# The second norm's mean and variance earlier in the fill of an attention pipeline, and three window sums without a fold on GpSimd

## The chip, the cores and the metric

The kernel runs on one core of one Trainium2 chip, in float32 (some matmuls in the float32r format). The metric is the device time of one execution in microseconds. "The time" below is that; the span is the stretch from the first to the last instruction in the profile.

## The reference

```python
# x: 64 x 64 features x 375 frames, padded to 376 = 47 windows of 8
scores  = einsum('bwkf,of->bwko', xp, w) + b
weights = softmax(scores, axis=2)             # over the 8 frames of a window
h = sum(xp * weights, axis=2)                 # 64 x 47 x 64

xn = layernorm(h)                             # over the 64 features
q, k = einsum(xn, Q), einsum(xn, K)           # 8 heads, rank 32
attn = softmax(q @ k.T / 8)                   # 47 x 47 for each sample and head
h = h + einsum('bhtd,hde->bte', attn @ xn, VO)

H = gelu(layernorm(h) @ W1 + b1)              # 256 wide
probs = softmax(H @ Wg + bg); e = argmax(probs)
h = h + probs[e] * (H @ Wd[e] + bd[e])        # one of 8 experts per token
```

## The kernel before

The 64 samples are laid out as 32 pairs: one sample of a pair on partitions 0 to 63 (its features), the other on 64 to 127. `hT` holds the pooled tokens, 32 pairs x 47 tokens. There are no loops at run time and no scheduler. Each engine has a block in which its instructions are written in their order, and semaphores tie the engines together. Below, TensorE is PE in the rows, VectorE DVE, ScalarE ACT, GpSimd POOL and SyncE SP.

**Pooling** goes by rounds n of two pairs (16 rounds). In rounds 0 to 7 TensorE spreads the window weights over the features into PSUM (`early_round`), and VectorE and GpSimd multiply one pair each. From round 8 on the weights come back from memory by DMA into `wb` (three buffers, `spread_by_dma` on SyncE, which waits for the product three rounds back), and GpSimd multiplies both pairs: `product(n)`, 128 x 752. VectorE then sums each window's 8 values into `hT`: `window_sum(n)`. For the rounds in `FOLDED` GpSimd first adds the second half of each window to the first (`fold(n)`), so that VectorE has 376 columns to read and not 752. `PRODUCTS` says behind which normalisation of the attention loop a product stands on GpSimd; `SUMS` and `SUMS_AHEAD` say in which step VectorE takes a sum.

**The norms** go by quarters q of the tokens (8 pairs, 376 columns). `centre(n)` on TensorE subtracts the mean over features by one matmul, `spread(n)` on ScalarE squares, `variance(n)` on TensorE averages the squares, `inverse_root(n)` on ScalarE is Ln and Exp, `scale(n)` on VectorE multiplies into `XQ`, and `exchanged(n)`/`swapped(n)` (TensorE/ScalarE) make a copy with the halves exchanged. `idle_work` is matmuls on zeros whose result nobody reads.

**Attention** has 16 steps k, four to a quarter. A step is: `flip_x(k)` (two transposes) and `make_g(k)` (scores' right factor) on TensorE; `evac_g(k)` on ScalarE (two copies of 504 columns out of PSUM banks 0 and 1, which the next step's flips need free); `scores(k)` on TensorE; `max_sub(k)` on VectorE (a maximum, then the subtraction into `Ex`); `exp(k)` on ScalarE; `row_sum(k)` on VectorE (sum, then reciprocal `rrec`); `normalise(k)` on GpSimd; `transpose_p(k)` on TensorE, `evac_t(k)` on ScalarE, `context(k)` on TensorE, `evac_c(k)` on ScalarE, `project(k)` on TensorE and `residual(k)` on VectorE. The first steps are written out by hand (the fill), then a loop over i runs the full pipeline: in turn i GpSimd has `normalise(i - 1)`, TensorE `transpose_p(i - 3)`, `flip_x(i + 1)`, `make_g(i + 1)`, `context(i - 3)`, `scores(i)` and `project(i - 4)`. `scores(i)` waits for `max_sub(i - 1)`, since both use PSUM banks 2 and 3. `centre(2)` waits for `window_sum(11)`.

After the 16 steps the feed-forward part follows (from about 120 us), on TensorE for the most part: `block_of` (line 1115) multiplies by all experts' weights, and VectorE picks the chosen one (lines 840 and 843).

Lines named in the rows: 953 is `make_g`, 944 `flip_x`, 922 `centre`, 934 `variance`, 966 `scores`, 980 `transpose_p`, 885 `idle_work`; 496 `evac_g`, 475 the squares of `spread`, 501 `exp`, 507 `evac_t`; 719 `scale`, 726 and 728 `max_sub`, 736 `row_sum`, 688 `window_sum`; 360 `product`, 370 `fold`, 375 `normalise`.

Of the kernel before, what the change touches and what calls it, by code (L numbers as in the profile page):

```python
# [13 lines left out]
def audio_tower_kernel(nc, x, tok_w, tok_b, Q, K, VO, W1, b1, Wg, bg, Wd, bd, out):  # L14
# [29 lines left out]
    NROUND = NPAIR // 2  # L44
# [1 line left out]
    EARLY = 8  # L46
    NWB = 3

    FOLDED = (6, 7, 8, 9, 10, 11)

    GROUPS = [(0, 2), (8, 6)]

    with ExitStack() as ctx:
# [111 lines left out]
        def psLN(n):  # L165
            return bank[:, 0 if n == 0 else 7 if n < NQ + 2 else 4, 0:LNW]
# [44 lines left out]
        def after(eng, s, v):  # L211

            if v > 0:
                eng.wait_ge(s, v)
# [11 lines left out]
            return pair, g, i // 4, i % 4  # L226


        PRODUCTS = {1: [9, 10], 2: [11], 3: [12], 4: [13], 5: [14], 6: [15]}

        SUMS_AHEAD = {8: [15]}
        SUMS = {4: [11], 5: [12], 6: [13], 7: [14]}
# [11 lines left out]
        def live(k):  # L244
            return 0 <= k < NSTEP
# [88 lines left out]
        def _(pool):  # L334
# [30 lines left out]
            def fold(n):  # L365
                if n < EARLY:
                    pool.wait_ge(s_prod, n + 1)
                pool.wait_ge(s_prodp, n + 1)
                v = prod[:, n % 4].rearrange("p j (w k) -> p (j w) k", k=WIN)
                pool.tensor_tensor(v[:, :, 0:WIN // 2], v[:, :, 0:WIN // 2], v[:, :, WIN // 2:WIN], ALU.add).then_inc(s_fold, 1)  # L370

            def normalise(k):
                pool.wait_ge(s_rec, k + 1)
                v = Ex[k % 4][:, :, :, :, 0:NW].rearrange("p h g c u -> p (h g c) u")
                pool.tensor_tensor(v, v, rrec[k % 2][:, :].unsqueeze(2).to_broadcast([P, 16, NW]), ALU.mult).then_inc(s_pn, 1)  # L375
# [40 lines left out]
            for i in range(LAST + 1):  # L416
                if live(i - 1):
                    normalise(i - 1)
                for n in PRODUCTS.get(i, []):
                    product(n)  # L420
                    if n in FOLDED:
                        fold(n)
                if i == WEIGHTS_AT:
                    fine_weights()
                if i in SPLIT_AT:
                    split_tokens(SPLIT_AT[i])
                if i in MEAN_AT and i > 10:
                    split_squares(MEAN_AT[i])
# [18 lines left out]
        def _(act):  # L447
# [24 lines left out]
            def spread(n):  # L472
                if n < 3:
                    act.wait_ge(s_mean, n + 1)
                    nc.scalar.activation(sq[:, :], psLN(n), ACT.Square).then_inc(s_sq, 1)
                    if n == 2:

                        nc.scalar.copy(cen[:, :], psLN(n)).then_inc(s_cen, 1)
                else:
                    act.wait_ge(s_cen, n - 1)  # L480
                    if n >= NQ:

                        after(act, s_var, n if n > NQ else 0)
                        nc.scalar.activation(sq_coarse[:, :], cen[:, :], ACT.Square).then_inc(s_sqc, 1)
                    nc.scalar.activation(sq[:, :], cen[:, :], ACT.Square).then_inc(s_sq, 1)

            def inverse_root(n):
                act.wait_ge(s_var, n + 1)
                link(act, nc.scalar.activation(sq[:, :], psVar(n), ACT.Ln, bias=eps[:, 0:1]), s_ln, n + 1)
                nc.scalar.activation(rstd[:, :], sq[:, :], ACT.Exp, scale=-0.5).then_inc(s_rstd, 1)  # L490

            def evac_g(k):
                after(act, s_c, k - 3)
                for a in range(2):
                    act.wait_ge(s_g, k * 2 + (a + 1))
                    nc.scalar.copy(GX[k % 4][:, a * GX_COLS:(a + 1) * GX_COLS], psG[:, a, 0:GX_COLS]).then_inc(s_gev, 1)  # L496

            def exp(k):
                act.wait_ge(s_sub, k + 1)
                v = Ex[k % 4][:, :, :, :, 0:NW].rearrange("p h g c u -> p (h g c) u")  # L500
                nc.scalar.activation(v, v, ACT.Exp, scale=float(F) ** -0.5).then_inc(s_exp, 1)  # L501
# [57 lines left out]
            evac_g(1)  # L559
            exp(0)  # L560
            evac_g(2)
            evac_g(3)
            spread(1)
            inverse_root(1)
            exp(1)
            evac_t(0)
            swapped(1)
            exp(2)
# [60 lines left out]
        def _(dve):  # L629
# [50 lines left out]
            def window_sum(n):  # L680
                if n < EARLY:
                    dve.wait_ge(s_prod, n + 1)
                dve.wait_ge(s_prodp, n + 1)
                v = prod[:, n % 4].rearrange("p j (w k) -> p j w k", k=WIN)
                if n in FOLDED:
                    dve.wait_ge(s_fold, FOLDED.index(n) + 1)
                    v = v[:, :, :, 0:WIN // 2]
                nc.vector.tensor_reduce(hT[:, 2 * n:2 * n + 2, :], v, AX.X, ALU.add).then_inc(s_pool, 1)
# [19 lines left out]
            def scale(n):  # L708
                dve.wait_ge(s_rstd, n + 1)
                q = n % NQ  # L710
                if n < 2:
                    dve.wait_ge(s_mean, n + 1)
                    c = psLN(n).rearrange("p (r t) -> p r t", t=NW)
                else:
                    dve.wait_ge(s_cen, n - 1)
                    c = cen[:, :].rearrange("p (r t) -> p r t", t=NW)
                v = rstd[:, :].rearrange("p (r t) -> p r t", t=NW)
                if n < NQ:
                    nc.vector.tensor_tensor(XQ[:, q, :, 0, 0:NW], c, v, ALU.mult).then_inc(s_xn, 1)
                else:  # L720
                    nc.vector.tensor_tensor(xn2[:, q * QP:(q + 1) * QP, :], c, v, ALU.mult).then_inc(s_xn2, 1)

            def max_sub(k):
                dve.wait_ge(s_s, k * 2 + 2)
                sS = psS.rearrange("p h (g u) -> p h g u", u=NW)
                link(dve, nc.vector.tensor_reduce(rmax[:, :].rearrange("p (h g) -> p h g", h=2), sS, AX.X, ALU.max), s_max, k + 1)  # L726
                after(dve, s_t, 2 * (k - 3))
                nc.vector.tensor_tensor(Ex[k % 4][:, :, :, :, 0:NW].rearrange("p h g c u -> p h (g c) u"), sS,  # L728
                                        rmax[:, :].rearrange("p (h g) -> p h g", h=2).unsqueeze(3).to_broadcast([P, 2, 8, NW]),
                                        ALU.subtract).then_inc(s_sub, 1)  # L730

            def row_sum(k):
                dve.wait_ge(s_exp, k + 1)
                after(dve, s_rec, k)
                v = Ex[k % 4][:, :, :, :, 0:NW].rearrange("p h g c u -> p (h g c) u")
                link(dve, nc.vector.tensor_reduce(rsum[:, :], v, AX.X, ALU.add), s_sum, k + 1)  # L736
                after(dve, s_pn, k - 1)
                nc.vector.reciprocal(rrec[k % 2][:, :], rsum[:, :]).then_inc(s_rec, 1)  # L738
# [30 lines left out]
            max_sub(1)  # L769
            row_sum(0)  # L770
            window_sum(8)
            scale(1)
            max_sub(2)
            row_sum(1)
            max_sub(3)
            window_sum(9)
            row_sum(2)
            window_sum(10)
            for i in range(4, NSTEP + 1):
                if i in MEAN_AT:  # L780
# [88 lines left out]
        def _(pe):  # L869
# [12 lines left out]
            def idle_work(n, where=0):  # L882

                for _ in range(n):
                    mm(bank[:, where, 0:T], warm[:, 0:P], warm[:, :], start=True, stop=True)  # L885
# [50 lines left out]
            def flip_x(k):  # L936
                q, r0 = k // QS, 2 * (k % QS)
                if k % QS == 0:
                    pe.wait_ge(s_xn, q + 1)
                    pe.wait_ge(s_swap[q], 32)  # L940
                after(pe, s_gev, 2 * k)
                for r in range(2):

                    nc.tensor.transpose(psG[:, r, GW:GX_COLS],
                                        XQ[:, q, r0 + r, :, :].rearrange("p s t -> p (s t)"), ident[:, :])

            def make_g(k):
                q, r0 = k // QS, 2 * (k % QS)
                for c2 in range(2):
                    for a in range(2):  # L950
                        c = 2 * a + c2
                        for h2 in range(2):
                            last = mm(psG[h2 * F:h2 * F + F, a, c2 * G4:(c2 + 1) * G4],  # L953
                                      qk[a * F:a * F + F, c * P + h2 * F:c * P + h2 * F + F],
                                      XQ[a * F:a * F + F, q, r0:r0 + 2, :, 0:NW].rearrange("p r s t -> p (r s) t"), start=True, stop=True)
                        if c2 == 1:
                            last.then_inc(s_g, 1)
# [105 lines left out]
            scores(1)  # L1063
            flip_x(2)
            make_g(2)
            flip_x(3)
            make_g(3)
            centre(1)
            idle_work(1, 4)
            variance(1)  # L1070
            scores(2)
            idle_work(2, 4)
# [154 lines left out]
```

## Time and profile before

| | |
|---|---|
| median of 3 timed runs | 180.24 us (179.75 to 184.07) |
| the profiled execution's own time | 179.55 us |
| its span | 177.7 us |
| busy: TensorE matmuls / VectorE / ScalarE / GpSimd | 158.3 / 125.7 / 100.8 / 85.6 us |
| granted clock of TensorE, mean | 0.995 |

The durations in the rows are those of the profiled execution. Its time is 1.85 us longer than its span: what lies around the instructions. The fill of the attention pipeline lies between 31 and 50 us, the full loop between 50 and 112 us.

### The profile page before, as it was taken

The numbers are of one execution on the slowest core, as the hardware profiler recorded it, in microseconds if no ns is written. First come the engines' busy times: TensorE is split into PE (matmuls) and PEld (weight loads), VectorE is DVE, ScalarE is ACT, GpSimd is POOL, SyncE is SP. The second block draws the span as 40 slices with busy tenths as digits, with TensorE's granted clock in tenths as the row PEclk, the third lists the DMA queues.
The fourth block names the chain that finished last, engine by engine and source line by source line (L and its number), as shares of the span: only waits on it lengthen the run. The fifth ranks groups of instructions, "written<-read, shape, count | busy, mean of one in ns | idle before, by whom it ended". The sixth has DMA issues, their size and how long they took to land.

```text
span 177.7 us, 4774 instructions
## 1 busy us (share of the span) xinstructions
PE 158.3 (89%) x1912; PEld 109.8 (62%) x1912; DVE 125.7 (71%) x240; ACT 100.8 (57%) x179; POOL 85.6 (48%) x90
## 2 busy tenths in 40 slices
PE   7596997949999999999969899998999999999970
PEld 4261242524678678777858677766768677767750
DVE  2426836794888889997647768638767977977893
ACT  2003214664777888797868797685482792771200
POOL 6400904788999955334944653642190450421400
PEclk9999999999999999999999999999999999999997
DMA  0999990093223200000000000000000100100101
GB/s 15 305 350 378 379 186 0 12 240 111 89 90 95 84 4 4 0 4 4 0 4 4 0 2 4 6 4 0 0 19 6 22 12 9 22 16 12 24 16 27
DMA packets 14543, 11.36 MB, mean 64 GB/s; under 512 B 8217, under 2 KB 14521, under 8 KB 14521
## 3 DMA queue, kind: packets, MB, share of 16 engines
q1 hardware_dynamic: 12723, 10.67, 20.2%
q10 hardware_dynamic: 1797, 0.39, 1.1%
q8 instruction: 15, 0.25, 0.7%
q14 instruction: 8, 0.06, 0.1%
HBM read 10.23 MB, written 0.82 MB: 62 GB/s over the span
## 4 chain that ended last, share of the span: by engine, by line
PE 65%; DVE 12%; issue 6%; POOL 6%; ACT 5%; DMA 4%; SPq 1%; POOLq 0%; DVEq 0%; ACTq 0%
PE bank L1115 16%; PE bank L980 5%; PE bank L953 5%; PE bank L992 5%; PE bank L1003 5%; PE bank L966 4%; DMA x_sb<-in_x_dram 4%; PE bank L1017 3%; POOL Ex L375 3%; PE bank L877 3%; PE bank L890 3%; PE bank L885 2%; DVE ysel L843 2%; ACT GXall L496 2%; DVE x_sb L840 2%
## 5 line engine op out<-in xcount | busy, mean ns | idle before, releaser
L375 POOL TENSOR_TENSOR Ex<-Ex,rrec 128x752 f32<-128x752 f32 x16 | 23.2, 1449 | 25.7 <-DVE rrec L738 25.7
L436 POOL TENSOR_TENSOR h_fine<-x_sb,h_coarse 128x752 fp32r<-128x752 f32 x8 | 14.4, 1806 | 28.4 <-DVE gates_sq L832 20.8
L840 DVE TENSOR_TENSOR x_sb<-bank,gates_sq 128x512 f32<-128x512 f32 x24 | 16.5, 687 | 8.4 <-PE bank L1115 8.3
L1115 PE MATMUL bank<-wd_coarse,h_coarse 128*128 128x512 f32 x48 | 20.6, 429 | 0.0
L496 ACT COPY GXall<-bank 128x504 f32<-128x504 f32 x32 | 17.1, 589 | 4.8 <-PE bank L953 4.8
L736 DVE TENSOR_REDUCE rsum<-Ex 128x16 f32<-128x752 f32 x16 | 14.9, 933 | 6.9 <-ACT Ex L501 6.8
L1115 PE MATMUL bank<-wd_coarse,h_fine 128*128 128x512 f32 x48 | 18.9, 394 | 0.0
L1115 PE MATMUL bank<-wd_fine,h_coarse 128*128 128x512 f32 x48 | 18.9, 394 | 0.0
L843 DVE TENSOR_REDUCE ysel<-x_sb 128x64 f32<-128x512 f32 x24 | 16.5, 686 | 0.8
L726 DVE TENSOR_REDUCE rmax<-bank 128x16 f32<-128x752 f32 x16 | 14.7, 922 | 2.1 <-PE bank L966 2.1
L980 PE MATMUL bank<-ident,Ex 111*128 111x111 f32 x128 | 15.5, 264 | 0.5 <-DVE C L700 0.3
L728 DVE TENSOR_TENSOR Ex<-bank,rmax 128x752 f32<-128x752 f32 x16 | 15.1, 941 | 0.5
L885 PE MATMUL bank<-warm 128*128 128x376 f32 x32 | 13.8, 562 | 1.3 <-DVE warm L630 1.3
L966 PE MATMUL bank<-GXall,XQ 64*64 64x188 f32 x256 | 13.3, 321 | 1.8 <-DVE Ex L728 1.4
L1003 PEld LDWEIGHTS bank<-C,VOg 128*64 128x64 f32 x256 | 10.9, 135 | 6.4 <-issue 2.8
L360 POOL TENSOR_TENSOR prod<-x_sb,wb 128x752 f32<-128x752 f32 x8 | 14.5, 1818 | 0.6 <-DMA wb<-wrows 0.6
L1003 PE MATMUL bank<-C,VOg 128*64 128x94 f32 x256 | 13.9, 249 | 0.8 <-DVE C L700 0.8
L363 POOL TENSOR_TENSOR prod<-x_sb,wbc 128x376 f32<-128x376 f32 x8 | 7.8, 1003 | 14.1 <-ACT wbc L465 14.1
L980 PEld LDWEIGHTS bank<-ident,Ex 111*128 111x128 f32 x128 | 12.4, 141 | 2.9 <-issue 1.1
L507 ACT COPY PT<-bank 128x376 f32<-128x376 f32 x28 | 11.9, 479 | 4.0 <-PE bank L980 4.0
L501 ACT ACTIVATE Ex<-Ex 128x752 f32<-128x752 f32 x16 | 13.4, 840 | 0.8 <-DVE Ex L728 0.8
L953 PE MATMUL bank<-XQ,qk 64*64 64x188 f32 x256 | 13.9, 332 | 0.0
(122 smaller groups left out, 305.4 us busy)
## 6 DMA issues: line engine op xcount, KB each, us to landing
x_sb<-in_x_dram SPq DMA_DIRECT2D x8, 750.0 KB, 11.8
wb<-wrows SPq DMA_DIRECT2D x16, 188.0 KB, 3.5
out_dram<-osb SPq DMA_DIRECT2D x23, 23.5 KB
wd_sb<-in_L_ffn_Wd_dram SPq DMA_DIRECT2D x2, 256.0 KB
k_sb<-in_L_attn_K_dram ACTq DMA_DIRECT2D x2, 64.0 KB, 4.9
VOg<-in_L_attn_VO_dram ACTq DMA_DIRECT2D x4, 32.0 KB, 6.7
w_sb<-in_L_ffn_W_dram SPq DMA_DIRECT2D x2, 64.0 KB
out_dram<-osb SPq DMA_DIRECT2D x7, 3.2 KB
```

What stands on the lines that cost most here:

```text
L375: pool.tensor_tensor(v, v, rrec[k % 2][:, :].unsqueeze(2).to_broadcast([P, 16, NW]), ALU.mult).then_inc(s_pn, 1)
L496: nc.scalar.copy(GX[k % 4][:, a * GX_COLS:(a + 1) * GX_COLS], psG[:, a, 0:GX_COLS]).then_inc(s_gev, 1)
L728: nc.vector.tensor_tensor(Ex[k % 4][:, :, :, :, 0:NW].rearrange("p h g c u -> p h (g c) u"), sS, rmax[:, :].rearrange("p (h g) -> p h g", ...
L736: link(dve, nc.vector.tensor_reduce(rsum[:, :], v, AX.X, ALU.add), s_sum, k + 1)
L840: link(dve, nc.vector.tensor_tensor(z[:, j % 2, :, :], psY[j].rearrange("p (c e) -> p c e", e=E), gate[:, 2 * j + b2, :].unsqueeze(1).to_b ...
L843: nc.vector.tensor_reduce(ysel[:, j, :], z[:, j % 2, :, :], AX.X, ALU.add).then_inc(s_ys, 1)
L885: mm(bank[:, where, 0:T], warm[:, 0:P], warm[:, :], start=True, stop=True)
L953: last = mm(psG[h2 * F:h2 * F + F, a, c2 * G4:(c2 + 1) * G4], qk[a * F:a * F + F, c * P + h2 * F:c * P + h2 * F + F], XQ[a * F:a * F + F, ...
L966: last = mm(psS[half * F:half * F + F, h2, b2 * G4:(b2 + 1) * G4], XQ[h2 * F:h2 * F + F, q, r0 + r, b2 ^ h2, :], g_cols(GX[k % 4], h2, b2, ...
L980: last = nc.tensor.transpose(psT[:, g, y * P:y * P + TOP], Ex[k % 4][0:TOP, h2, g, 2 * cc:2 * cc + 2, :].rearrange("p c u -> p (c u)"), id ...
L1003: last = mm(psO(k)[b2 * F:b2 * F + F, :], VOg[:, cp, cc, :], C[k % 2][:, cp, b2, :, cc, :], start=(cp + cc == 0), stop=(cp + cc == 2))
L1115: last = mm(psY[j], h[t % 2][:, c, t0:t0 + P], w[:, c, :], start=(c == 0 and i == 0), stop=(c == HCH - 1 and i == 2))
```

## The change

1. TensorE: `centre(1)` and one warming matmul stand between `make_g(2)` and `flip_x(3)`, and no longer behind `make_g(3)`.
2. ScalarE: `spread(1)` (squares), `exp(1)` and `inverse_root(1)` stand in that order ahead of `evac_g(3)`; before, `evac_g(3)` came first and `exp(1)` last.
3. VectorE: `row_sum(1)` stands ahead of `scale(1)`, where it stood behind `max_sub(2)`; `row_sum(2)` stands ahead of `window_sum(9)`.
4. GpSimd: rounds 9, 10 and 11 are no longer folded (VectorE's sums of them read 752 columns), and each normalisation from the first on is followed by one product, where rounds 9 and 10 both stood behind the first. Product 15 thereby goes from turn 6 to turn 7.

```diff
--- before.py
+++ after.py
@@ -46,7 +46,7 @@
     EARLY = 8
     NWB = 3
 
-    FOLDED = (6, 7, 8, 9, 10, 11)
+    FOLDED = (6, 7, 8)
 
     GROUPS = [(0, 2), (8, 6)]
 
@@ -226,7 +226,7 @@
             return pair, g, i // 4, i % 4
 
 
-        PRODUCTS = {1: [9, 10], 2: [11], 3: [12], 4: [13], 5: [14], 6: [15]}
+        PRODUCTS = {n - 8: [n] for n in range(9, NROUND)}
 
         SUMS_AHEAD = {8: [15]}
         SUMS = {4: [11], 5: [12], 6: [13], 7: [14]}
@@ -418,8 +418,6 @@
                     normalise(i - 1)
                 for n in PRODUCTS.get(i, []):
                     product(n)
-                    if n in FOLDED:
-                        fold(n)
                 if i == WEIGHTS_AT:
                     fine_weights()
                 if i in SPLIT_AT:
@@ -559,10 +557,10 @@
             evac_g(1)
             exp(0)
             evac_g(2)
+            spread(1)
+            exp(1)
+            inverse_root(1)
             evac_g(3)
-            spread(1)
-            inverse_root(1)
-            exp(1)
             evac_t(0)
             swapped(1)
             exp(2)
@@ -769,12 +767,12 @@
             max_sub(1)
             row_sum(0)
             window_sum(8)
+            row_sum(1)
             scale(1)
             max_sub(2)
-            row_sum(1)
             max_sub(3)
+            row_sum(2)
             window_sum(9)
-            row_sum(2)
             window_sum(10)
             for i in range(4, NSTEP + 1):
                 if i in MEAN_AT:
@@ -1063,10 +1061,10 @@
             scores(1)
             flip_x(2)
             make_g(2)
+            centre(1)
+            idle_work(1, 4)
             flip_x(3)
             make_g(3)
-            centre(1)
-            idle_work(1, 4)
             variance(1)
             scores(2)
             idle_work(2, 4)
```

On TensorE, in the fill, before (from `scores(1)` on; `bank` is PSUM, `warm` the zeros of `idle_work`):

```order
L966 MATMUL bank<-GXall,XQ 64x188 x8
L944 MATMUL bank<-ident,XQ 128x128 x2
L953 MATMUL bank<-XQ,qk 64x188 x8
L944 MATMUL bank<-ident,XQ 128x128 x2
L953 MATMUL bank<-XQ,qk 64x188 x8
L922 MATMUL bank<-hT,center64 128x376
L885 MATMUL bank<-warm 128x376
L934 MATMUL bank<-sq,mean64 128x376
L966 MATMUL bank<-GXall,XQ 64x188 x8
```

and now:

```order
L964 MATMUL bank<-GXall,XQ 64x188 x8
L942 MATMUL bank<-ident,XQ 128x128 x2
L951 MATMUL bank<-XQ,qk 64x188 x8
L920 MATMUL bank<-hT,center64 128x376
L883 MATMUL bank<-warm 128x376
L942 MATMUL bank<-ident,XQ 128x128 x2
L951 MATMUL bank<-XQ,qk 64x188 x8
L932 MATMUL bank<-sq,mean64 128x376
L964 MATMUL bank<-GXall,XQ 64x188 x8
```

`centre(1)` (`hT,center64`) and its warming matmul have moved ahead of the fourth step's flips and G product; the rest keeps its order. The lines of the changed kernel are two lower.

On ScalarE, from `exp(0)` (`Ex0`) on, before (`GXall` is what `evac_g` writes, `rstd` the root):

```order
L501 ACTIVATE Ex0<-Ex0 128x16x47
L496 COPY GXall<-bank 128x504 x4
L475 ACTIVATE sq<-bank 128x376
L489 ACTIVATE sq<-bank,eps 128x376
L490 ACTIVATE rstd<-sq 128x376
L501 ACTIVATE Ex1<-Ex1 128x16x47
L507 COPY PT0<-bank 128x376 x2
L470 COPY XQ<-bank 128x8x47
```

and now:

```order
L499 ACTIVATE Ex0<-Ex0 128x16x47
L494 COPY GXall<-bank 128x504 x2
L473 ACTIVATE sq<-bank 128x376
L499 ACTIVATE Ex1<-Ex1 128x16x47
L487 ACTIVATE sq<-bank,eps 128x376
L488 ACTIVATE rstd<-sq 128x376
L494 COPY GXall<-bank 128x504 x2
L505 COPY PT0<-bank 128x376 x2
```

Of the four copies that stood in a row, the two of `evac_g(3)` are now behind the Ln and Exp of the root, and `exp(1)` (`Ex1`) stands between the squares and the Ln.

On GpSimd, from the fold of round 8 on, before (`wb1`, `wb2`, `wb0` are the weights of rounds 9, 10 and 11):

```order
L370 TENSOR_TENSOR prod<-prod 128x94x4
L375 TENSOR_TENSOR Ex0<-Ex0,rrec0 128x16x47
L360 TENSOR_TENSOR prod<-x_sb,wb1 128x752
L370 TENSOR_TENSOR prod<-prod 128x94x4
L360 TENSOR_TENSOR prod<-x_sb,wb2 128x752
L370 TENSOR_TENSOR prod<-prod 128x94x4
L375 TENSOR_TENSOR Ex1<-Ex1,rrec1 128x16x47
L360 TENSOR_TENSOR prod<-x_sb,wb0 128x752
L370 TENSOR_TENSOR prod<-prod 128x94x4
L375 TENSOR_TENSOR Ex2<-Ex2,rrec0 128x16x47
```

and now:

```order
L370 TENSOR_TENSOR prod<-prod 128x94x4
L375 TENSOR_TENSOR Ex0<-Ex0,rrec0 128x16x47
L360 TENSOR_TENSOR prod<-x_sb,wb1 128x752
L375 TENSOR_TENSOR Ex1<-Ex1,rrec1 128x16x47
L360 TENSOR_TENSOR prod<-x_sb,wb2 128x752
L375 TENSOR_TENSOR Ex2<-Ex2,rrec0 128x16x47
L360 TENSOR_TENSOR prod<-x_sb,wb0 128x752
```

Between `normalise(0)` (`Ex0`) and `normalise(1)` (`Ex1`) four instructions stood, and now one.

## Rows read from the trace of the kernel before

**Rows 1.** Windows: length, busy us of each engine, granted clock, DMA share, GB/s.

```profile
42.00:47.00 5.00, 4.93 (x34) 2.78 (x33) 1.88 (x3) 3.18 (x8) 4.92 (x4) 1.00 0.30 98
60.00:82.00 22.00, 22.00 (x442) 17.44 (x440) 18.73 (x30) 18.18 (x35) 10.18 (x7) 1.00 0.01 2
82.00:108.00 26.00, 22.99 (x457) 18.29 (x451) 18.00 (x31) 20.74 (x40) 14.99 (x13) 1.00 0.01 3
```

**Rows 2.** Chain that ended last, 37 to 54 us: start, us, what.

```profile
41.49 1.06 ACT GXall L496 x2
42.55 0.40 ACT sq L475
```

**Rows 3.** Timeline, 38 to 51 us: start, us, engine, line, operation, idle before.

```profile
38.21 0.87 PE L953 MATMUL bank<-XQ,qk 64*64 64x188 f32 x16
...
38.55 0.93 DVE L726 TENSOR_REDUCE rmax<-bank 128x16 f32<-128x752 f32 x1
39.11 1.06 ACT L496 COPY GXall<-bank 128x504 f32<-128x504 f32 x2 [1.35 <-PE bank L953]
...
40.22 0.44 PE L944 MATMUL bank<-ident,XQ 128*128 128x128 f32 x2 [1.15 <-ACT GXall L496]
...
40.59 0.87 PE L953 MATMUL bank<-XQ,qk 64*64 64x188 f32 x16
...
41.39 0.90 PE L922 MATMUL bank<-hT,center 128*128 128x376 f32 x2
...
42.12 0.80 PE L885 MATMUL bank<-warm 128*128 128x376 f32 x2
42.43 0.50 ACT L475 ACTIVATE sq<-bank 128x376 f32<-128x376 f32 x1
...
42.99 0.90 PE L934 MATMUL bank<-sq,mean 128*128 128x376 f32 x2
...
44.95 0.82 ACT L501 ACTIVATE Ex<-Ex 128x752 f32<-128x752 f32 x1
...
45.08 0.55 DVE L719 TENSOR_TENSOR XQ<-bank,rstd 128x376 f32<-128x376 f32 x1 [3.09 <-ACT rstd L490]
...
46.57 0.85 ACT L507 COPY PT<-bank 128x376 f32<-128x376 f32 x2 [0.80 <-PE bank L980]
...
47.60 0.87 PE L966 MATMUL bank<-GXall,XQ 64*64 64x188 f32 x16
...
50.24 0.77 PEld L980 LDWEIGHTS bank<-ident,Ex 111*128 111x128 f32 x8 [0.30 <-POOL Ex L375]
```

**Rows 4.** Groups by line and form, 34 to 82 us: count, busy us, mean ns.

```profile
L360 POOL TENSOR_TENSOR prod<-x_sb,wb 128x752 f32<-128x752 f32 x8 | 14.5, 1818 | 0.6 <-DMA wb<-wrows 0.6
...
L370 POOL TENSOR_TENSOR prod<-prod 128x376 f32<-128x376 f32 x6 | 5.9, 987 | 0.3
...
L688 DVE TENSOR_REDUCE hT<-prod 128x94 f32<-128x752 f32 x6 | 5.5, 918 | 0.0
...
L688 DVE TENSOR_REDUCE hT<-prod 128x94 f32<-128x376 f32 x6 | 3.0, 518 | 0.0
```

**Rows 5.** Timeline, 52 to 58 us, VectorE's idle times and fifth step's scores.

```profile
52.95 0.94 DVE L736 TENSOR_REDUCE rsum<-Ex 128x16 f32<-128x752 f32 x1 [0.49 <-ACT Ex L501]
...
55.09 0.94 DVE L728 TENSOR_TENSOR Ex<-bank,rmax 128x752 f32<-128x752 f32 x1
...
57.38 0.82 PE L966 MATMUL bank<-GXall,XQ 64*64 64x188 f32 x16
57.39 0.94 DVE L736 TENSOR_REDUCE rsum<-Ex 128x16 f32<-128x752 f32 x1 [0.75 <-ACT Ex L501]
```

**Rows 6.** Timeline, 68 to 73 us, sixth normalisation and last window sum.

```profile
68.86 1.45 POOL L375 TENSOR_TENSOR Ex<-Ex,rrec 128x752 f32<-128x752 f32 x1 [1.03 <-DVE rrec L738]
...
72.86 0.88 DVE L688 TENSOR_REDUCE hT<-prod 128x94 f32<-128x752 f32 x1
```

**Rows 7.** Instructions of line 885: ns min/median/max.

```profile
L885 PE MATMUL bank<-warm x32: 479/479/994, 1.3 to 45.7; 128*128 128x376 f32 x32
```

## The prediction

> **What bounds the kernel now.** I read the busy time of each engine by stretch first, to see where TensorE is full and where it waits. From 60 to 82 us it is busy 22.00 us of 22, and from 82 to 108 us 22.99 of 26 [rows 1]. So a step of the attention loop costs what its matmuls cost, and earlier work on another engine shortens nothing there; what can be gained is in the fill of the pipeline, before the loop is full. The chain of waits for that fill comes next [rows 2]. It goes through ScalarE's copies of the fourth step's product (`evac_g(3)`, to 42.55), then through `spread(1)` (the squares of the second norm) and into `variance(1)` on TensorE at 42.99. The timeline shows how these are tied together [rows 3]. The reader is to see four things there.
>
> - `make_g(2)` starts at 38.21 and `flip_x(3)` only at 40.22: the row shows 1.15 us of idle time on TensorE, until `evac_g(2)` on ScalarE ends at 39.11 + 1.06 = 40.17.
> - `centre(1)` starts at 41.39, after `make_g(3)`, though its last input (`window_sum(7)`) has long been there: VectorE starts `max_sub(1)`, which stands behind it in its order, at 38.55.
> - The squares can't start with it: ScalarE is in `evac_g(3)`. They start at 42.43, and the variance at 42.99.
> - From the variance a chain leads to `scores(3)` at 47.60: the variance, Ln and root on ScalarE, `scale(1)` on VectorE at 45.08 (which had been idle for 3.09 us, since 41.99), `max_sub(2)`, and `scores(3)`. That is 47.60 - 42.99 = 4.61 us.
>
> From `scores(3)` on the critical work is that of the full loop. Between 82 and 108 us TensorE has waits again, but for work of the same steps (the fourth norm and the split of the tokens on GpSimd), which starts earlier when the step does.
>
> **The move of the centre.** In the changed order TensorE does `centre(1)` and one warming matmul behind `make_g(2)`. The last input is there: `window_sum(7)` ends before 38.7. What follows a G product starts 0.80 us after it (`make_g(3)` at 40.59, `centre(1)` at 41.39), so `centre(1)` starts at 38.21 + 0.80 = 39.01, the warming one 0.73 us later (41.39 to 42.12) at 39.74, and `flip_x(3)` another 0.73 later at 40.47. Before, it was at 40.22. The two matmuls cost 1.46 us and 1.21 of it lies in the idle time: 0.25 us is paid [rows 3]. `make_g(3)` follows 0.37 us later (40.22 to 40.59) at 40.84, and `variance(1)` at 40.84 + 0.80 = 41.64.
>
> ScalarE must have the squares by then. `evac_g(2)` ends at 40.17; the squares start there (the centre ends about 39.9) and the variance could follow 0.56 us later (42.43 to 42.99), at 40.7. That is before 41.64, so TensorE's own order decides. The variance starts 42.99 - 41.64 = 1.35 us earlier.
>
> **What the chain behind it does.** The 4.61 us from variance to `scores(3)` is four operations in a row. Each must be free of new work in front:
>
> - ScalarE: `exp(1)` now stands between squares and Ln. It takes 0.82 us, from about 40.6 to 41.4; Ln can't start before the variance ends, 41.64 + 0.90 = 42.54. Hidden, with 1.1 us to spare.
> - VectorE: `row_sum(1)` now stands ahead of `scale(1)`. VectorE is free for it at 41.99; the row sum takes 0.94 and the reciprocal of its 16 columns, by estimate, a few tenths, so both end near 43.2 and at the latest by 43.4. `scale(1)` can start at 45.08 - 1.35 = 43.73. Hidden, with 0.3 to 0.5 us to spare. This is what used to stand behind `max_sub(2)` on VectorE, so `max_sub(3)` loses that predecessor.
> - ScalarE again: `evac_g(3)` goes behind the root. The root ends where `scale(1)` starts, at 43.73; the two copies take 1.06 and end at 44.79. `scores(3)` wants them at 46.25, and `evac_t(0)`, behind them, can start at 46.57 - 1.35 = 45.22. 0.43 us to spare.
>
> So `scores(3)` starts at 41.64 + 4.61 = 46.25, which is 1.35 us earlier.
>
> **GpSimd.** The next place where the gain could be lost is `transpose_p(1)`, whose first weight load starts at 50.24 after a wait for `normalise(1)`, which therefore ended at about 50.2 [rows 3]. With the old order on GpSimd the gain would end here. Between the first two normalisations it runs two products and two folds, 2 x 1.82 + 2 x 0.99 = 5.6 us. Now one product stands there: fold 9, product 10 and fold 10 go, 0.99 + 1.82 + 0.99 = 3.80 us [rows 4], and the reciprocal that it needs is there at 43.2, so `normalise(1)` ends at about 46.4, where `transpose_p(1)` is wanted at 50.24 - 1.35 = 48.9. After that one product and one normalisation, 1.82 + 1.45 = 3.3 us, stand in a step of the loop, which takes over 4 us (`window_sum(15)` of one step at 72.86, `normalise(6)` of the step before it at 68.86). The removed folds (3 x 0.99 us) are worth nothing by themselves beyond that.
>
> **VectorE pays for the folds.** Sums 9, 10 and 11 read 752 columns and not 376: 0.92 for 0.52 us, 0.40 each [rows 4]. Sums 9 and 10 add 0.80 us between `max_sub(3)` and `row_sum(3)`, where VectorE was idle for 0.49 us (it waited for `exp(3)`), so `row_sum(3)` and `max_sub(4)` slip by 0.31 against the shifted schedule. `max_sub(4)` ended at 55.09 + 0.94 = 56.03, and `scores(5)`, which waits for it, starts at 57.38: 1.35 us to spare, 1.04 left. Sum 11 adds 0.40 more behind it, 0.71 in all, against 0.75 us of idle time before `row_sum(4)` [rows 5]. All three are hidden, the last one barely.
>
> **The last products.** Product 15 moves to the turn after `normalise(6)`. That starts 1.35 earlier, at 67.51, ends at 68.96; the product ends at 70.8. `window_sum(15)`, which stands ahead of `max_sub(8)`, wants it at 72.86 - 1.35 = 71.51 [rows 6]. 0.7 us to spare, and as much again before `scores(9)` would wait. SyncE's reloads of the weight rows wait for the product three rounds back. Each product now has a turn of its own, so a reload has two whole turns, over 8 us, before its rows are read, and nothing else that is wanted stands behind it on SyncE until the outputs. No order of matmuls changes behind 47 us.
>
> **Sum.** From variance on: +0.25 us paid at `flip_x(3)` is in the 41.64, so the whole effect is -1.35 us, carried unchanged through a loop in which TensorE is the bound. Against the profiled execution's 179.55 us that gives 178.20. The median of the three timed runs is 180.24, 0.4% above the profiled one; against it the forecast is -0.75%, and within the 2% that a measurement of this kernel can about tell from no change. Bounds of the unknown: the gain can't exceed 42.99 - 40.7 = 2.3 us (the variance as soon as its squares are there), and the nearest rows for a loss are the three longer sums, 1.2 us, if all of it is on the path.
>
> **Rivals.**
>
> *VectorE becomes the bound and the gain is given back there.* For it: by the row sums, maxima and subtractions VectorE is busy 18.73 of 22 us in the full loop, and its margin in the steps 4 and 5 is the one worked out above, 0.04 us at the least. If the three longer sums are on the path, it is -1.35 + 1.2: 179.4 us. Against it: what follows in order is `scores(5)`, with 1.04 us to spare. The Trainium skill (VectorE: DVE Perf Modes, Rules for kernel authors) speaks for this rival: `tensor_reduce` runs at the basic rate only, is the slowest operation of the engine, and should be restructured on a hot path, whereas the change gives it more to read. By that rule the time would be this rival's; the rows at 0.92 and 0.52 us agree with the rate, and whether the path is hot is what the idle times decide.
>
> *ScalarE's queue holds the step.* `evac_g(3)` now stands in front of `evac_t(0)`, `swapped(1)` and `exp(2)`. If the root comes 0.45 us later than worked out, every further delay shifts `flip_x(4)`; with the whole 1.06 us of the two copies on the path, 178.2 + 1.06 = 179.3 us.
>
> *TensorE runs slower in the fill.* The warming matmul moves from before the variance to before `flip_x(3)`. If the granted clock fell between 41.4 and 47, matmuls there would take about twice as long; the slowest warming matmul of this trace took 994 ns, the usual one 479 [rows 7]. With only the variance and `scores(3)` of them on the path that is 0.90 + 0.87 = 1.8 us, with all that TensorE does from 42 to 47 us it is 4.9, so 180.0 to 183.1, say 181.5 us, slower than before. It decides as soon as the granted clock of that stretch is well under 1. Against it: it is 1.00 in every one of those stretches [rows 1], and the change closes the longest gap there and opens none.
>
> **How the numbers follow.** Forecast 0.68; VectorE gives it back 0.14; ScalarE's queue 0.10; slower clock 0.04; a gain larger than worked out (the variance nearer to its squares, to 177.3) 0.04. Range: 177.4 to 180.1, which takes in the two rivals that give back the gain and the offset of the timed median. Faster by over 2% would take 3.6 us, more than the bound of 2.3: 0.03. Slower by over 2%: the clock rival at its upper end, 0.03. The rest is 0.94.
>
> **What the changed profile would show.** Right: `centre(1)` at about 39.0, `flip_x(3)` at 40.5, the variance at 41.6 to 41.7, `scores(3)` at 46.2 to 46.3, `transpose_p(1)` at 48.9 with no wait for GpSimd, and every later row of TensorE 1.3 to 1.4 us earlier. Wrong: a wait of TensorE for `Ex` of VectorE after 50 us, a wait of VectorE at `window_sum(15)`, a wait for `evac_t(0)`, or a granted clock under 1 before 60 us. The forecast falls if the shift of TensorE's rows isn't the same at 47, 60 and 82 us.

## The result and the profile after

| | before | changed |
|---|---|---|
| lowest time | 179.46 us (20 runs) | 177.71 us (20 runs) |
| median | 180.30 us | 177.92 us |
| profiled execution, time / span | 179.55 / 177.7 us | 177.80 / 176.0 us |

The ratio of the two kernels is 0.9861, with a 95% interval of 0.9824 to 0.9898; the lowest times stand at 0.990. The forecast was 0.9925 (178.20 to 179.55 us). In some executions of nearly every kernel TensorE's mean granted clock is lower and the time up to 5 us longer; the traces of such executions show the clock falling for a few us in the first 40 us, ahead of what the change touches, so below kernels are compared by their lowest times and by distances within one trace.

The changed kernel is faster by 1.75 us in the profiled pair, 1.35 of which were forecast. The windows first, each 1.5 us earlier than its like in [rows 1] (length, busy us of TensorE, its weight loads, VectorE, ScalarE and GpSimd, granted clock, DMA share, GB/s):

```profile
40.50:45.50 5.00, 5.00 (x50) 3.13 (x49) 4.43 (x8) 3.30 (x8) 4.51 (x4) 1.00 0.28 85
58.50:80.50 22.00, 22.00 (x442) 17.45 (x440) 18.72 (x30) 18.17 (x35) 11.28 (x8) 1.00 0.06 17
```

The full loop is unchanged, 22.00 us busy of 22, and behind it (80.5 to 106.5 us) it is 22.98 of 26. The stretch 1.5 us ahead of the first of [rows 1] is now full on TensorE, 5.00 of 5, with a granted clock of 1.00. The timeline of the fill, to be held against [rows 3] (start, us, engine, line two lower than before, operation, idle before):

```profile
39.01 0.90 PE L920 MATMUL bank<-hT,center 128*128 128x376 f32 x2
...
39.75 0.80 PE L883 MATMUL bank<-warm 128*128 128x376 f32 x2
...
40.38 0.38 PE L942 MATMUL bank<-ident,XQ 128*128 128x128 f32 x2
...
40.69 0.87 PE L951 MATMUL bank<-XQ,qk 64*64 64x188 f32 x16
...
41.49 0.90 PE L932 MATMUL bank<-sq,mean 128*128 128x376 f32 x2
...
43.45 1.04 ACT L494 COPY GXall<-bank 128x504 f32<-128x504 f32 x2
43.58 0.55 DVE L717 TENSOR_TENSOR XQ<-bank,rstd 128x376 f32<-128x376 f32 x1 [0.46 <-ACT rstd L488]
...
44.83 1.47 POOL L375 TENSOR_TENSOR Ex<-Ex,rrec 128x752 f32<-128x752 f32 x1
...
46.10 0.87 PE L964 MATMUL bank<-GXall,XQ 64*64 64x188 f32 x16
...
48.72 0.98 PE L978 MATMUL bank<-ident,Ex 111*128 111x111 f32 x8
```

`centre(1)` stands at 39.01 where it stood at 41.39, `flip_x(3)` at 40.38 (before 40.22), the variance at 41.49 (before 42.99), `scale(1)` at 43.58 (45.08), `scores(3)` at 46.10 (47.60): 4.61 us after the variance, as before. `normalise(1)` ends at 46.30, and `transpose_p(1)` starts at 48.72 with no wait. From there to the last quarter of the feed-forward part every row of TensorE is 1.50 us earlier.

Another 0.22 us appears only in the tail, on VectorE. Before, ahead of the first multiply of the last quarter:

```profile
163.98 0.40 PE L1115 MATMUL bank<-wd_coarse,h_fine 128*128 128x512 f32 x1
...
165.33 0.21 DVE L832 TENSOR_TENSOR gates_sq<-lmask,lrec 128x48 f32<-128x48 f32 x1
...
165.79 0.69 DVE L840 TENSOR_TENSOR x_sb<-bank,gates_sq 128x512 f32<-128x512 f32 x1 [0.25 <-PE bank L1115]
```

and after:

```profile
163.82 0.21 DVE L830 TENSOR_TENSOR gates_sq<-lmask,lrec 128x48 f32<-128x48 f32 x1
...
164.07 0.69 DVE L838 TENSOR_TENSOR x_sb<-bank,gates_sq 128x512 f32<-128x512 f32 x1
```

The gates are written at 165.33 and 163.82, 1.51 us apart; before, the multiply starts 0.46 us after the gates do, and now 0.25 us. The profile names TensorE's product as what it waited for, but the last of the six matmuls of the block that it reads starts at 163.98 and is done at 164.38, 1.4 us earlier, so that can't be it.

The chain of waits of the changed kernel no longer runs over ScalarE's copies and squares ahead of the variance [rows 2]:

```profile
41.56 0.83 PE bank L932 x2
...
43.19 1.46 PE bank L883 x4
...
46.06 0.04 issue
46.10 0.87 PE bank L964 x16
```

Without a gap from the variance (41.56) over `scores(2)`, two warming matmuls, the transposes and the exchange it reaches `scores(3)`: from the variance on it is TensorE's own order, and not Ln, root and VectorE as the prediction has it. That is not new. The chain of the kernel before, behind the variance at 42.99, runs over the same matmuls:

```profile
44.69 1.46 PE bank L885 x4
...
47.56 0.04 issue
```

The other path, over VectorE, ends at nearly the same moment. Its last piece in the changed kernel is `max_sub(2)`:

```profile
45.01 0.94 DVE L726 TENSOR_TENSOR Ex<-bank,rmax 128x752 f32<-128x752 f32 x1
```

It ends at 45.95, and `scores(3)` starts 0.15 us later, in the kernel before as well (47.45 and 47.60). So two paths of almost one length lead from the variance to `scores(3)`, in both kernels.

### The profile page after: what moved, and what is told of

The parts are those of the page before. It is cut to its first block, busy times and chain, and to the rows that moved or that the text cites. A ratio compares the mean times of both kernels' runs of the same rounds, so it can differ in the third digit from the quotient of the medians.

```text
span 176.0 us, 4768 instructions
## 1 busy us (share of the span) xinstructions
PE 158.1 (90%) x1912; PEld 109.9 (62%) x1912; DVE 127.3 (72%) x240; ACT 100.8 (57%) x179; POOL 82.8 (47%) x87
## 4 chain that ended last, share of the span: by engine, by line
PE 64%; DVE 14%; issue 6%; POOL 6%; DMA 4%; ACT 3%; SPq 1%; POOLq 0%; DVEq 0%; ACTq 0%
PE bank L1113 14%; PE bank L978 5%; PE bank L951 5%; PE bank L990 5%; PE bank L1001 5%; PE bank L964 4%; DMA x_sb<-in_x_dram 4%; PE bank L1015 3%; POOL Ex L375 3%; PE bank L875 3%; PE bank L883 3%; DVE ysel L841 3%; DVE x_sb L838 3%; PE bank L888 3%; PE bank L942 2%
```

## The experiments

Each kernel is named by its label. At their lowest the kernel before is at 179.46 us and the changed kernel at 177.71.

### Which half of the change carries it

`e1_norm_only`: the kernel before with the new order of the norm, GpSimd as it was.

```diff
-            flip_x(3)
-            make_g(3)
             centre(1)
             idle_work(1, 4)
+            flip_x(3)
+            make_g(3)
             variance(1)
...
-            evac_g(3)
             spread(1)
+            exp(1)
             inverse_root(1)
-            exp(1)
+            evac_g(3)
...
+            row_sum(1)
             scale(1)
             max_sub(2)
-            row_sum(1)
```

> The kernel before with the new order of TensorE, ScalarE and row_sum(1), but the old folds and products on GpSimd. Theory (the earlier variance is worth 1.5 us at scores(3), and GpSimd must be relieved for it to pass transpose_p(1)): scores(3) at about 46.1, but transpose_p(1) still at 50.2, behind normalise(1); evac_g(4) is then early, so flip_x(5) follows the transposes directly, at about 51.2 where it was at 51.49. Gain 0.3 us of the 1.5: 179.2 us. Rival A (the norm's move is the whole gain): transpose_p(1) at 48.7 and 178.0 us. Rival B (the folds are the whole gain): 179.5 us and scores(3) at 47.6.

Lowest time 179.25 us. Timeline:

```profile
46.08 0.87 PE L966 MATMUL bank<-GXall,XQ 64*64 64x188 f32 x16
...
48.73 1.45 POOL L375 TENSOR_TENSOR Ex<-Ex,rrec 128x752 f32<-128x752 f32 x1
...
50.23 0.98 PE L980 MATMUL bank<-ident,Ex 111*128 111x111 f32 x8 [1.46 <-POOL Ex L375]
```

`scores(3)` has its 1.5 us, and `transpose_p(1)` loses them again: TensorE waits 1.46 us for `normalise(1)`, which starts behind two products and two folds. Behind `transpose_p(2)`, which waits for GpSimd once more, 0.27 us stay (54.48 for 54.75), and 0.2 to 0.3 in the time. Rival A falls.

`e2_pool_only`: the kernel before with GpSimd's new order and the sums that go with it (no fold behind products 9 to 11, and `row_sum(2)` ahead of `window_sum(9)`).

```diff
-    FOLDED = (6, 7, 8, 9, 10, 11)
+    FOLDED = (6, 7, 8)
...
-        PRODUCTS = {1: [9, 10], 2: [11], 3: [12], 4: [13], 5: [14], 6: [15]}
+        PRODUCTS = {n - 8: [n] for n in range(9, NROUND)}
```

> The kernel before with only the new GpSimd order (three folds gone, one product per turn) and the window sums that go with it. Theory: the variance stays at 42.99 and scores(3) at 47.60; normalise(1) waits for its reciprocal and ends at 50.1; no gain at transpose_p(1) beyond 0.03 us: 179.5 us. Rival B (the folds on GpSimd are the gain): 178.0 us. Rival C (VectorE pays for the longer sums): up to 1.2 us more, 180.7 us, with waits of TensorE for VectorE behind 50 us.

Lowest 179.27 us. `normalise(1)` now waits 3.80 us for its reciprocal, so GpSimd has time to spare, and nothing of it reaches the fill:

```profile
47.55 0.87 PE L964 MATMUL bank<-GXall,XQ 64*64 64x188 f32 x16
...
48.62 1.45 POOL L375 TENSOR_TENSOR Ex<-Ex,rrec 128x752 f32<-128x752 f32 x1 [3.80 <-DVE rrec L736]
```

`scores(3)` is at 47.55, with all rows from 37 us on 0.05 us early. The 0.2 us of gain are the tail's: here, too, the multiply follows the gates at once. So rivals B and C fall in the fill and the loop, and the two halves together (1.75) are worth more than their sum (0.2 + 0.2): 1.5 us appear only where the norm is earlier and GpSimd lets that through.

`e3_folds_kept`: the changed kernel, rounds 9 to 11 folded, one product per turn.

```diff
-    FOLDED = (6, 7, 8)
+    FOLDED = (6, 7, 8, 9, 10, 11)
...
                     product(n)
+                    if n in FOLDED:
+                        fold(n)
```

> The changed kernel with rounds 9 to 11 folded again, each fold right behind its product, one product per turn. Theory: one product and one fold (2.8 us) still leave normalise(1) ending at 47.4, ahead of transpose_p(1) at 48.7, so only the split of the two products matters and not the folds: as the changed kernel, 177.8 us, TensorE's rows the same within 0.05 us from 40 to 82 us. Rival (the folds had to go): normalise(1) late, up to 1 us more, 178.8 us.

Lowest 177.99 us. The profiled execution had the lower clock early (0.66 from 10 to 20 us), so all its rows are 2.18 us late from the first of the fill on; the distances count:

```profile
41.19 0.90 PE L922 MATMUL bank<-hT,center 128*128 128x376 f32 x2
...
48.09 1.45 POOL L375 TENSOR_TENSOR Ex<-Ex,rrec 128x752 f32<-128x752 f32 x1
...
48.28 0.87 PE L966 MATMUL bank<-GXall,XQ 64*64 64x188 f32 x16
...
50.90 0.98 PE L980 MATMUL bank<-ident,Ex 111*128 111x111 f32 x8
```

From `centre(1)` to `scores(3)` it is 7.09 us (changed kernel 7.09), to `transpose_p(1)` 9.71 (9.71), and `normalise(1)` ends 1.36 us ahead of that. So the folds behind the products did not have to go once product 10 and its fold no longer stood ahead of `normalise(1)`. That the second product itself had to go is not shown. Both products without their folds were not run; by an estimate from `e1_norm_only`, where `normalise(1)` starts at 48.73, 2 x 0.99 us less would end it at 48.20, which is also ahead of `transpose_p(1)` at 48.72. The 0.28 us that it is slower than the changed kernel lie in the tail: VectorE's wait ahead of the last quarter's multiply is back (0.27 us).

`e4_rowsum_behind`: the changed kernel, `row_sum(1)` behind `max_sub(2)` as before.

```diff
-            row_sum(1)
             scale(1)
             max_sub(2)
+            row_sum(1)
```

> The changed kernel with row_sum(1) behind max_sub(2) again. Theory: scores(3) stays at 46.1; the reciprocal is ready at about 47.1 and normalise(1) ends at 48.6, just ahead of transpose_p(1) at 48.72; max_sub(3) starts 1.2 us later than it could, but still before its need: no loss, 177.8 us, at most 0.2 us more. Rival (the early row sum is what carries the gain to the transposes): transpose_p(1) late and 178.3 us or more.

Lowest 177.73 us, as the changed kernel. `normalise(1)` comes 2.3 us later and is still in time:

```profile
47.09 1.45 POOL L375 TENSOR_TENSOR Ex<-Ex,rrec 128x752 f32<-128x752 f32 x1 [2.26 <-DVE rrec L736]
...
48.65 0.98 PE L978 MATMUL bank<-ident,Ex 111*128 111x111 f32 x8
```

It ends at 48.54, `transpose_p(1)` starts at 48.65 without a wait. This part of the change is worth nothing by itself.

### The tail

`e10_three_waits`: the changed kernel with three waits on VectorE for a fold that is long done.

```diff
+                if 9 <= n <= 11:
+                    dve.wait_ge(s_fold, 3)
```

> The changed kernel with three waits more on VectorE, ahead of window sums 9, 10 and 11, each for the third fold, which is long done. No engine has more work and nothing is held. Theory D (the 0.22 us by which the changed kernel's tail is shorter comes from VectorE's three fewer waits in its program): VectorE is again idle for about 0.25 us ahead of the multiply behind the last gates, at 164 us, and the span is 176.2 us, the time 178.0. Rival (those 0.22 us come from the moment at which the tail starts, or from GpSimd's folds): no such idle time, 177.7 to 177.8 us.

Lowest 178.00 us (three runs at 178.00 to 178.09), 0.29 above the changed kernel. The profiled execution was again one with the lower clock early; its tail:

```profile
168.25 0.21 DVE L832 TENSOR_TENSOR gates_sq<-lmask,lrec 128x48 f32<-128x48 f32 x1
...
168.71 0.69 DVE L840 TENSOR_TENSOR x_sb<-bank,gates_sq 128x512 f32<-128x512 f32 x1 [0.25 <-PE bank L1115]
```

0.46 us from gates to multiply, with 0.25 us of idle time, 110 us after the three instructions that were added. Over all traces: the wait is there in the kernel before, `e1_norm_only`, `e3_folds_kept` and this one, which have the three waits, and not in the changed kernel and the other nine, which lack them. That adding these waits brings it is shown; whether three other instructions on VectorE would do the same was not tried. How is open: the count of instruction fetches on the page doesn't go with it (8 in the kernel before and here, 7 in the others, with and without the idle time).

### The tie at scores(3)

`e6_less_warm2`: one warming matmul behind `scores(2)` instead of two.

```diff
             scores(2)
-            idle_work(2, 4)
+            idle_work(1, 4)
```

> The changed kernel with one warming matmul instead of two behind scores(2). Theory (scores(3) is held by TensorE's own order to 46.06 and by max_sub(2) to 46.0, a tie): transpose_p(0) and exchanged(1) 0.73 us earlier, scores(3) at 46.05 all the same, 177.75 us. Rival (TensorE's order alone is the bound): scores(3) at 45.4 and 177.1 us. Rival (the clock needs that matmul): granted clock under 1 between 44 and 50, and slower.

Lowest 177.77 us. `transpose_p(0)` (line 978) starts at 43.88, 0.61 us earlier, and TensorE then waits 0.67 us for `max_sub(2)`:

```profile
46.12 0.87 PE L964 MATMUL bank<-GXall,XQ 64*64 64x188 f32 x16 [0.67 <-DVE Ex L726]
```

The clock stays at 1.00 there. VectorE's path alone holds `scores(3)` at 46.1.

`e7_var_first`: the variance ahead of `make_g(3)`.

```diff
             flip_x(3)
-            make_g(3)
             variance(1)
+            make_g(3)
```

> The changed kernel with variance(1) between flip_x(3) and make_g(3). Theory (as for the run with one warming matmul: a tie): the variance at 40.75, the root 0.74 us earlier, scale(1) at about 43.1 since row_sum(1) stands ahead of it, max_sub(2) done 0.5 us earlier, but TensorE comes to scores(3) only at 46.06 as before: 177.75 us. Rival (the chain through the variance is the bound, as my prediction had it): scores(3) at 45.6 and 177.3 us.

Lowest 177.43 us, 0.28 less, and my theory missed that:

```profile
40.61 0.90 PE L932 MATMUL bank<-sq,mean 128*128 128x376 f32 x2
...
41.44 0.87 PE L951 MATMUL bank<-XQ,qk 64*64 64x188 f32 x16
...
42.13 0.82 PE L964 MATMUL bank<-GXall,XQ 64*64 64x188 f32 x16
...
43.03 0.48 DVE L717 TENSOR_TENSOR XQ<-bank,rstd 128x376 f32<-128x376 f32 x1
...
45.75 0.87 PE L964 MATMUL bank<-GXall,XQ 64*64 64x188 f32 x16
```

The variance is 0.88 us earlier, and `scale(1)` starts at 43.03 as expected, behind `row_sum(1)`. `max_sub(2)` ends at 45.34, so now TensorE's own order decides, and it comes to `scores(3)` at 45.75 and not at 46.06. Two things make up the 0.3 us. In this order `scores(2)` follows `make_g(3)` after 0.69 us, and the variance follows `flip_x(3)` after 0.24; in the changed kernel `make_g(3)` to the variance is 0.80 and the flips to `make_g(3)` 0.31. With 0.05 us behind `scores(2)` the same matmuls in another order take TensorE 0.23 us less. The other 0.11 us lie between the exchange matmuls and `scores(3)`: 0.74 us here (45.01 to 45.75), where nothing is waited for, and 0.85 in the changed kernel (45.25 to 46.10). So there TensorE could have had `scores(3)` at 45.99, and `max_sub(2)` held it to 46.10: the two paths are 0.1 us apart, with VectorE's the longer. 0.88 us earlier at the variance give 0.35 at `scores(3)`, where the second path takes over.

`e8_var_first_less_warm`: both edits.

> Both of the edits of the two runs above in one kernel: variance(1) ahead of make_g(3), and one warming matmul behind scores(2). Theory (the two paths to scores(3) tie, so only both together pay): scores(3) at 45.6, now held by VectorE, whose row_sum(1) stands ahead of scale(1); gain 0.5 us against the changed kernel, 177.3 us. Rival (each pays alone): the sum of the two gains measured alone.

Lowest 177.33 us, `scores(3)` at 45.62 as expected. The chain of waits is now VectorE's, with `row_sum(1)` (`rsum`, 42.04) ahead of `scale(1)`:

```profile
42.04 0.94 DVE rsum L734
...
43.17 0.49 DVE XQ L717
...
45.62 0.87 PE bank L964 x16
```

`scores(3)` is 0.13 us beyond `e7_var_first` and the lowest time 0.10, where `e6_less_warm2` alone gave nothing.

`e11_all_three`: both, and `row_sum(1)` behind `max_sub(2)` again.

> Variance ahead of make_g(3), one warming matmul behind scores(2), and row_sum(1) behind max_sub(2) again. Theory (in the run with the first two edits VectorE's row sum holds scale(1) back by 0.35 us; put behind, it costs nothing, since normalise(1) has time until 47.9): scale(1) at 42.8, scores(3) at 45.25, transpose_p(1) at 47.9 without a wait for GpSimd; 177.0 us. Rival (normalise(1) becomes late): scores(3) at 45.25 but transpose_p(1) held, 177.3 us or more.

Lowest 176.92 us, every row as expected:

```profile
45.26 0.87 PE L964 MATMUL bank<-GXall,XQ 64*64 64x188 f32 x16
...
46.33 1.45 POOL L375 TENSOR_TENSOR Ex<-Ex,rrec 128x752 f32<-128x752 f32 x1 [1.40 <-DVE rrec L736]
...
47.88 0.98 PE L978 MATMUL bank<-ident,Ex 111*128 111x111 f32 x8
```

`scale(1)` starts at 42.74, `scores(3)` at 45.26, and `normalise(1)` ends at 47.78, 0.1 us ahead of `transpose_p(1)`. The early row sum of the change, worth nothing where it was made, costs 0.4 us here.

`e12_all_no_warm`: the same without the warming matmul behind `centre(1)`.

> The three edits of the run above, and the warming matmul behind centre(1) gone too. Theory: flip_x(3) at 40.22, but the variance waits for its squares until about 40.6 as before, so the warming matmul costs nothing: as the run above, 177.0 us, scores(3) within 0.05 us. Rival (the clock needs it): granted clock under 1 in the fill and over 178 us.

Lowest 176.83 us. In a profiled execution with the lower clock early (rows 2.4 us late):

```profile
43.04 0.90 PE L932 MATMUL bank<-sq,mean 128*128 128x376 f32 x2
...
47.66 0.88 PE L964 MATMUL bank<-GXall,XQ 64*64 64x188 f32 x16
```

From the variance to `scores(3)` 4.62 us (`e11_all_three` 4.61), and `flip_x(3)` waits 0.32 us for `evac_g(2)` again: no gain of its own. `e5_no_warm` makes the same edit in the changed kernel:

```diff
             centre(1)
-            idle_work(1, 4)
             flip_x(3)
```

> The changed kernel without the warming matmul behind centre(1), all else as changed. Theory: flip_x(3) waits for evac_g(2) to 40.22, the variance comes at 41.35 for 41.49, scores(3) at 45.96 for 46.10: 0.14 us less, 177.65 us, the clock unchanged. Rival (my prediction's cost of 0.25 us for the two matmuls is what it is worth): 0.25 us less. Rival (the clock): under 1 between 39 and 48 and slower than 177.8 us.

Lowest 177.74 us.

```profile
40.27 0.44 PE L942 MATMUL bank<-ident,XQ 128*128 128x128 f32 x2 [0.32 <-ACT GXall L494]
...
46.05 0.87 PE L964 MATMUL bank<-GXall,XQ 64*64 64x188 f32 x16
```

Its rows from 37 us on are 0.03 us late, so `scores(3)` is 0.08 us earlier, not 0.14 or 0.25, and the time shows nothing of it. The granted clock from 40 us on was 1.00 in both.

At their lowest `e12_all_no_warm` is 0.88 us and `e11_all_three` 0.79 us below the changed kernel. The ratios don't separate them from it (0.9865 and 0.9877 to the kernel before, for the changed kernel's 0.9861); for `e11_all_three` the rows do, with `scores(3)` 0.84 us earlier.

### What a longer sum costs where VectorE is full

`e9_no_folds`: rounds 6, 7 and 8 not folded either.

```diff
-    FOLDED = (6, 7, 8)
+    FOLDED = ()
...
-            fold(6)
-            fold(7)
             product(8)
-            fold(8)
```

> The changed kernel with rounds 6, 7 and 8 not folded either, so three more window sums read 752 columns, this time where VectorE is full. Theory (a longer sum costs what no idle time of VectorE covers): sums 6 and 7 end 0.8 us later, centre(1) starts at 39.55, sum 8 and row_sum(1) then reach past the root, scale(1) at 44.35 for 43.58 and scores(3) at 46.9: 0.8 us of the 1.2, 178.6 us. Rival (longer sums are hidden here too): 177.8 us. Rival (GpSimd's three folds were on the path): faster than 177.7 us.

Lowest 178.34 us, 0.63 above the changed kernel. Its rows from 37 us on are 0.69 us late (`flip_x(2)` at 38.54 for 37.85). The granted clock was 0.50 from 12 to 14 us, and this execution took 0.74 us more than the lowest one, so that shift is put down to the clock:

```profile
37.50 2.61 DVE L683 TENSOR_REDUCE hT<-prod 128x94 f32<-128x752 f32 x3
...
40.17 0.90 PE L917 MATMUL bank<-hT,center 128*128 128x376 f32 x2 [0.40 <-DVE hT L683]
...
44.90 0.49 DVE L714 TENSOR_TENSOR XQ<-bank,rstd 128x376 f32<-128x376 f32 x1
...
47.36 0.87 PE L961 MATMUL bank<-GXall,XQ 64*64 64x188 f32 x16
```

The three sums in a row take 2.61 us (1.83 in the changed kernel); `centre(1)` waits 0.40 us for them and is 0.47 us late, `scale(1)` stands behind `row_sum(1)` and is 0.63 late, `scores(3)` 0.57. So 0.6 of the 1.2 us are paid, less than the 0.8 expected.

## Why the prediction was right, and where it missed

- **The bound.** Right. The full loop is the same to 0.02 us, and 1.50 us won at `scores(3)` are 1.50 us at 162 us.
- **The move of the centre.** The mechanism is right, and the term 1.35 us was mis-sized: it measured 1.50. Two spacings between matmuls were taken from rows in which other matmuls stand next to them: from the warming matmul to `flip_x(3)` 0.63 us and not 0.73, and from `flip_x(3)` to `make_g(3)` 0.31 and not 0.37. Why the second is shorter is not shown: it isn't that `flip_x(3)` no longer starts after a wait, since `flip_x(2)`, which starts without one, is also followed after 0.36 us (37.85 to 38.21).
- **What the chain behind it does.** 4.61 us, to the hundredth. `exp(1)`, `row_sum(1)` and `evac_g(3)` hid as worked out. But the prediction followed one path of two: TensorE's own order from the variance to `scores(3)` was already as long to 0.1 us in the kernel before, and its chain of waits ran there. The sum came out because both paths start at the variance and the change moved both by the same 1.50 us; for this part that is luck. The missed path shows where only the variance moves: 0.88 us earlier gave 0.35 (`e7_var_first`), so the "2.3 us at most" was not to be had by it alone. With the other two edits `e11_all_three` has it, `scores(3)` at 45.26, 2.34 us ahead of the kernel before.
- **GpSimd.** Right, and `e1_norm_only` shows it: with the old order the fill's 1.5 us end at `transpose_p(1)`. "The removed folds are worth nothing by themselves" holds for the fill once one product stands to a turn (`e3_folds_kept`), but not for the kernel: with them go three waits of VectorE, and with these 0.2 to 0.3 us in the tail.
- **VectorE pays for the folds.** Right that it hides. The shift of `row_sum(3)` was 0.20 us and not 0.31, and of `row_sum(4)` none. Timeline of the changed kernel, against [rows 5] less 1.50:

```profile
53.70 0.94 DVE L726 TENSOR_TENSOR Ex<-bank,rmax 128x752 f32<-128x752 f32 x1
...
55.88 0.82 PE L964 MATMUL bank<-GXall,XQ 64*64 64x188 f32 x16
55.89 0.94 DVE L734 TENSOR_REDUCE rsum<-Ex 128x16 f32<-128x752 f32 x1 [0.25 <-ACT Ex L499]
```

`max_sub(4)` ends at 54.64, 1.24 us ahead of `scores(5)`; 0.25 us of idle time before `row_sum(4)` are left where 0.04 were forecast. The rival by the Trainium skill's rule (VectorE: DVE Perf Modes, Rules for kernel authors) fell here and held in part in `e9_no_folds`: three `tensor_reduce` of twice the columns cost 0.6 us of their 1.2 where the path is hot.
- **The last products.** Right: product 15 ends at 70.61, and no wait appears at `window_sum(15)`.
- **The sum.** -1.75 us in the profiled pair for -1.35: 0.15 from the two spacings, 0.22 from the tail, which no step had, the rest rounding. The tail is the step that was missing: taking three waits out of VectorE's program mattered 110 us later.
- **The other rivals.** ScalarE's queue: `evac_g(3)` ends at 44.49 and `evac_t(0)` starts at 45.07, 0.58 us to spare. The clock stayed at 1.00 in the fill.

## What to carry to other kernels

Before an earlier start is counted as a gain, look for the next thing that the same matmul waits for and ask when that would be ready: here the norm's 1.5 us were worth 0.2 to 0.3 without GpSimd's new order, and GpSimd's new order nothing in the fill without the norm. Where a chain over other engines and an engine's own order end at one instruction at nearly the same moment, an edit can look worthless alone and pay behind another: one warming matmul less gave nothing by itself and 0.1 us behind the earlier variance, the later row sum nothing by itself and 0.4 behind both; test them together. And a sum made longer is free or dear by the idle time around it as well as by its length: sums longer by 1.2 us cost nothing at 50 to 56 us and 0.6 us at 37 to 43.

## What the runs showed that I had not expected

- Executions of the same instructions differ in their granted clock early on. In the trace of `e12_all_no_warm` it was 0.50, the lower of the two levels (1.2 GHz), from 12 to 16 us, where in the changed kernel it was 1.00, and all rows of the fill were 2.4 us late. In `e5_no_warm` it was 0.66 from 12 to 14 and 0.50 from 14 to 16 us, and the fill was only 0.03 us late. TensorE is busy for 2.41 of the 4 us from 12 to 16 in the changed kernel, and the instructions there are the same in all of these kernels. What makes it fall in one execution and not in the next is open.
- Three waits more in VectorE's program, for a semaphore long set, bring 0.25 us of idle time in its tail and 0.29 us in the time. The cause is open.
- The same matmuls of 376, 188 and 128 columns took TensorE 0.23 us more or less by their order alone, from the flips to the matmuls behind the next scores (`e7_var_first`).
- A warming matmul behind `centre(1)` and one of two behind `scores(2)` can go without any change in the granted clock from 40 us on.
